# Spreading node values to edges in three bf16 parts instead of float32

**Profiler page.** One profiled execution on the slowest core, in us unless ns is written; L12 is line 12 of the kernel. 1 busy time (PEld: TensorE's weight loads), 2 busy tenths in 40 slices (PEclk: granted clock), 3 DMA queues, 4 the chain that ended last, 5 costly groups with the idle time before them and its releaser, 6 DMA issues. The chain is left out here.

```text
span 10234.6 us, 159905 instructions
## 1 busy us (share of the span) xinstructions
PE 7980.2 (78%) x42704; PEld 5943.4 (58%) x42743; DVE 4696.9 (46%) x12866; ACT 1497.5 (15%) x2199; POOL 3633.0 (35%) x3461
## 2 busy tenths in 40 slices
PE   0466206666666569999889999989999969995999
PEld 0355103333432235555589999979999955553555
DVE  7777615555554422222256666656666650103011
ACT  2122001111111110100022222212222210000000
POOL 0777775555532000000065555545556510000000
PEclk9877657777766679999955555556556569997999
DMA  0222002222212146777521111111111126663666
GB/s 14 61 71 69 17 14 73 74 74 73 72 64 55 49 124 173 189 180 178 139 53 38 38 37 38 36 40 39 38 37 39 38 65 189 190 191 88 191 192 182
DMA packets 871568, 901.04 MB, mean 88 GB/s; under 512 B 421539, under 2 KB 820226, under 8 KB 864867
## 3 DMA queue, kind: packets, MB, share of 16 engines
q1 hardware_dynamic: 753541, 637.16, 22.6%
q0 software_dynamic: 109664, 179.92, 7.8%
q10 hardware_dynamic: 8064, 80.29, 1.9%
HBM read 722.84 MB, written 93.87 MB: 80 GB/s over the span
## 5 line engine op out<-in xcount | busy, mean ns | idle before, releaser
L1886 POOL DMA_INDIRECT d_row_ring<-table_att,src_at x1664 | 1766.6, 1062 | 1369.4 <-SPq L1843 802.1
L776 PE MATMUL psum<-b_hot 128*128 x2860 | 885.9, 454 | 1075.5 <-DVE b_hot L948 1018.4
L2380 PE MATMUL psum<-e_a_ring,e_parts 128*128 128x448 bf16 x8232 | 1579.1, 353 | 83.1 <-DVE e_parts L2462 75.9
L2380 PEld LDWEIGHTS psum<-e_a_ring,e_parts 128*128 128x128 bf16 x8232 | 806.7, 98 | 824.8 <-issue 89.0
L776 PEld LDWEIGHTS psum<-b_hot 128*128 x2860 | 315.6, 110 | 1590.6 <-issue 1463.9
L759 POOL DMA_INDIRECT b_row_ring<-edge_attr,b_entry x896 | 884.8, 987 | 975.4 <-SPq L737 735.3
L1926 PE MATMUL psum<-edges_out,edges_in 128*128 128x132 f32 x4896 | 1171.7, 433 | 22.8 <-DVE edges_out L2123 22.0
L1926 PEld LDWEIGHTS psum<-edges_out,edges_in 128*128 128x128 f32 x4896 | 1098.0, 333 | 28.2 <-DVE edges_out L2123 27.5
L351 POOL DMA_INDIRECT listed<-a_record,a_slot_no x832 | 927.8, 1115 | 341.9 <-issue 273.4
L1911 PE MATMUL psum<-edges_out,edges_in 128*128 128x28 f32 x4896 | 954.3, 359 | 59.1 <-ACT edges_in L1972 33.7
L1911 PEld LDWEIGHTS psum<-edges_out,edges_in 128*128 128x128 f32 x4896 | 934.8, 292 | 82.7 <-issue 58.0
(11 more groups left out here) (414 smaller groups left out, 7899.6 us busy)
## 6 DMA issues: line engine op xcount, KB each, us to landing
e_a_ring<-adjacency SPq DMA_DIRECT2D x1372, 224.0 KB, 2.8
c_a_ring<-adjacency SPq DMA_DIRECT2D x686, 224.0 KB, 2.9
adjacency<-b_line ACTq DMA_DIRECT2D x49, 1568.0 KB
a_cum<-edge_attr SPq DMA_DIRECT2D x103, 512.0 KB
d_row_ring<-table_att,src_at POOLq DMA_INDIRECT x1664
b_row_ring<-edge_attr,b_entry POOLq DMA_INDIRECT x896
listed<-a_record,a_slot_no POOLq DMA_INDIRECT x832
e_a_left<-adjacency_left SPq DMA_DIRECT2D x28, 224.0 KB, 3.2
```

The source lines that it names most:

```text
L776: mm = nc.tensor.matmul(ps[:, v, :], hot[:, at, j, 0:P].rearrange("p a f -> p (a f)"), hot[:, at, j, P + v * WIN:P + (v + 1) * WIN].rearra ...
L1886: pool.indirect_dma_start(out=row_ring[:, u % 4, g, :], out_offset=None, in_=table_att[layer], in_offset=bass.IndirectOffsetOnAxis(ap=src_ ...
L2380: mm = nc.tensor.matmul(psum[:, 2 * (turn % 2) + v, 0:WIN], parts[:, piece, s, :], a_ring[:, s % SEVEN, v * WIN:(v + 1) * WIN], start=(s = ...
```

**Timings so far.**

| | before |
|---|---|
| median of 3 runs | 10230.54 us (10212.95 to 10238.89) |
| profiled execution: time, span | 10236.32 us, 10234.6 us |
| PE, PEld, DVE, ACT, POOL busy | 7980.2, 5943.4, 4696.9, 1497.5, 3633.0 us |
| spread product (L1919, PE) | 836.0 us in 4896 records, 16 in a unit: 306 units, first at 5150.6 us, last at 8298.3 us |
| rank product (L1911), gather product (L1926), PE | 954.3 us, 1171.7 us |

**Computes.**

```python
def _gat_conv(x, W, a_src, a_dst, bias, src, dst, n_nodes):
    H, C = a_src.shape
    h = (x @ W).reshape(n_nodes, H, C)
    s_src = jnp.einsum('nhc,hc->nh', h, a_src)
    s_dst = jnp.einsum('nhc,hc->nh', h, a_dst)
    e = s_src[src] + s_dst[dst]
    e = jnp.where(e > 0, e, NEG_SLOPE * e)
    e_max = jax.ops.segment_max(e, dst, num_segments=n_nodes)
    e_exp = jnp.exp(e - e_max[dst])
    denom = jax.ops.segment_sum(e_exp, dst, num_segments=n_nodes)
    alpha = e_exp / denom[dst]
    msg = alpha[:, :, None] * h[src]
    out = jax.ops.segment_sum(msg, dst, num_segments=n_nodes)
    return out.reshape(n_nodes, H * C) + bias
```

**Modification.** The node values are split into three bf16 parts whose sum is exact: the logits once per layer (`to_parts`), the peaks in each unit. The spread multiplies bf16 by bf16, with 24 columns where there were 8, and `shift` first adds the three parts with a reduction. `from_dst` is kept in bf16 and `is_dst_b` moves into the room that this frees. `peak` releases the spread after the last part is made.

```diff
-            is_dst, from_dst = (flat_in[:, k * 3 * G * P:(k + 1) * 3 * G * P].rearrange("p (u g f) -> p u g f", u=3, g=G)
-                                for k in range(2))
+            is_dst = flat_in[:, 0:3 * G * P].rearrange("p (u g f) -> p u g f", u=3, g=G)
+            from_dst = flat_in[:, 3 * G * P:3 * G * P * 3 // 2].bitcast(BF16).rearrange("p (u g f) -> p u g f", u=3, g=G)
...
-            is_dst_b = sbb("is_dst_b", [P, 3, G, P], BF16)
+            is_dst_b = flat_in[:, 3 * G * P * 3 // 2:6 * G * P].bitcast(BF16).rearrange("p (u g f) -> p u g f", u=3, g=G)
...
-            to_edge = sbb("to_edge", [P, 3, 2, HEADS])
+            to_parts = sbb("to_parts", [P, NT + 1, HEADS, 3], BF16)
+            to_rest = sbb("to_rest", [P, NT + 1, HEADS])
+            to_edge = sbb("to_edge", [P, 3, 2, HEADS, 3], BF16)
...
-                        mm = nc.tensor.matmul(ps_spread[:, c, :, :].rearrange("p w f -> p (w f)"), from_dst[:, h, c, :],
-                                              to_edge[:, h, :, :].rearrange("p w f -> p (w f)"), start=True, stop=True)
+                        mm = nc.tensor.matmul(ps_spread[:, c, :], from_dst[:, h, c, :],
+                                              to_edge[:, h, :, :, :].rearrange("p w f k -> p (w f k)"), start=True, stop=True)
...
-                    B.by(V.tensor_copy(to_edge[:, h, 0, :], mine))
+                    B.by(V.tensor_copy(to_edge[:, h, 0, :, :], mine_parts))
...
-                    V.tensor_tensor(to_edge[:, h, 1, :], logit[:], now, ALU.max).then_inc(s_me, 1)
-                    dve.wait_ge(s_me, at + 1)
-                    B.by(V.tensor_tensor(drop[:, h, :], now, to_edge[:, h, 1, :], ALU.subtract))
+                    B.by(V.tensor_tensor(peaks[:], logit[:], now, ALU.max))
+                    B.settle(dve)
+                    B.by(V.tensor_copy(to_edge[:, h, 1, :, 0], peaks[:]))
+                    B.by(V.tensor_tensor(drop[:, h, :], now, peaks[:], ALU.subtract))
                     B.settle(dve)
                     dve.sem_inc(s_drop, 1)
-                    B.by(V.tensor_copy(now, to_edge[:, h, 1, :]))
+                    B.by(V.tensor_tensor(peak_rest[:], peaks[:], to_edge[:, h, 1, :, 0], ALU.subtract))
+                    B.by(V.tensor_copy(now, peaks[:]))
+                    B.settle(dve)
+                    B.by(V.tensor_copy(to_edge[:, h, 1, :, 1], peak_rest[:]))
+                    B.settle(dve)
+                    V.tensor_tensor(to_edge[:, h, 1, :, 2], peak_rest[:], to_edge[:, h, 1, :, 1], ALU.subtract).then_inc(s_me, 1)
...
-                    C.by(V.tensor_tensor(raw[:], rows_at(code[1])[:, :, FEAT:], ps_spread[:, :, 0, :], ALU.add))
+                    C.by(V.tensor_reduce(spread_sum[:].rearrange("p g w f -> p (g w f)"),
+                                         ps_spread.rearrange("p g (w k) -> p (g w) k", k=3), AX_X, ALU.add))
+                    C.settle(dve)
+                    C.by(V.tensor_tensor(raw[:], rows_at(code[1])[:, :, FEAT:], spread_sum[:, :, 0, :], ALU.add))
...
-                    C.by(V.tensor_tensor(raw[:], raw[:], ps_spread[:, :, 1, :], ALU.subtract))
+                    C.by(V.tensor_tensor(raw[:], raw[:], spread_sum[:, :, 1, :], ALU.subtract))
```

More of the change, by code:

```diff
@@ L1750, in gnn_kernel @@
             logit = sbb("logit", [P, HEADS])
-            to_edge = sbb("to_edge", [P, 3, 2, HEADS])
+            to_parts = sbb("to_parts", [P, NT + 1, HEADS, 3], BF16)
+            to_rest = sbb("to_rest", [P, NT + 1, HEADS])
+            to_edge = sbb("to_edge", [P, 3, 2, HEADS, 3], BF16)
+            peaks = sbb("peaks", [P, HEADS])
+            peak_rest = sbb("peak_rest", [P, HEADS])
+            spread_sum = sbb("spread_sum", [P, G, 2, HEADS])
             drop = sbb("drop", [P, 3, HEADS])
@@ L1760, in gnn_kernel @@
             y = [sbb(f"y{i}", [P, 4, D]) for i in range(2)]
-            turned = [is_dst_b[:, i, :, :].bitcast(F32).rearrange("p g f -> p (g f)").rearrange("p (j f) -> p j f", f=P)
+            turned = [flat_in[:, G * P * (9 + i) // 2:G * P * (10 + i) // 2].rearrange("p (j f) -> p j f", f=P)
                       for i in range(2)]
@@ L1810, in gnn_kernel @@
             ps_slots = [psum[:, 2 + h, 0:G * WITH].rearrange("p (g s) -> p g s", g=G) for h in range(3)]
-            ps_spread = psum[:, 6, 0:G * 2 * HEADS].rearrange("p (g w f) -> p g w f", g=G, w=2)
+            ps_spread = psum[:, 6, 0:G * 2 * HEADS * 3].rearrange("p (g k) -> p g k", g=G)
             ps_out = psum[:, 7, 0:FEAT]
@@ L2044, in _ @@
                 n_pass, last = passes_of(dve)
-                A, B, C, E_ = Stage(s_A, 2), Stage(s_B, 8), Stage(s_C, 3), Stage(s_E, 1)
+                A, B, C, E_ = Stage(s_A, 2), Stage(s_B, 12), Stage(s_C, 4), Stage(s_E, 1)
                 def rows_at(batch):
@@ L2076, in peak @@
                     mine = to_logit[:, one, :].rearrange("p a f -> p (a f)")
+                    mine_parts = to_parts[:, one, :, :].rearrange("p a f k -> p (a f) k")
                     dve.wait_ge(s_slots, at + 1)
@@ L2166, in _ @@
                     st4.by(V.tensor_tensor(all_logit[:], every, to_logit[:, 0:NT, :], ALU.add))
+                    st4.by(V.tensor_copy(to_parts[:, :, :, 0], to_logit[:]))
+                    st4.settle(dve)
+                    st4.by(V.tensor_tensor(to_rest[:], to_logit[:], to_parts[:, :, :, 0], ALU.subtract))
+                    st4.settle(dve)
+                    st4.by(V.tensor_copy(to_parts[:, :, :, 1], to_rest[:]))
+                    st4.settle(dve)
+                    st4.by(V.tensor_tensor(to_parts[:, :, :, 2], to_rest[:], to_parts[:, :, :, 1], ALU.subtract))
                     st4.settle(dve)
```

**Estimate beforehand.** TensorE was taken to bound the attention stage: 306 units, each 0.70 us shorter on average, save 214 us, less a few us for splitting node values once per layer. Forecast 10020 us, range 9900 to 10130.

**Outcome.** Run time went down by 1.7%.

The kernel after the change takes 10053.51 us (median of 4 runs, 10049.04 to 10055.42) against 10223.14 us before: ratio 0.9832, 95% interval 0.9815 to 0.9849. That is 170 us less, inside the predicted range and 34 us above the predicted time.

A forecast was written before the change was run, and what follows sets the result against it.

The forecast's parts named there:

- TensorE bounds the stage, and a wait of 2.76 us from spread to rank is the floor that stays: Attention stage: TensorE busy 492.97 of 500 us; compare and widening after the gather keep the rank product 2.76 us behind the spread.
- A unit at the lower clock falls from 11.12 to 9.80 us: Slow attention unit: spread to rank falls from 4.08 to 2.76 us, the 7.04 us to the next spread stay.
- A unit at the higher clock keeps 9.06 us, so the mean falls by 0.70 us: Fast attention unit already shows the wait and gains nothing; at the same mix the mean is 9.43 us, saving 214 us.
- The spread falls to about 1 us: Spread on TensorE: 16 float32 records become 8 in bf16, about 1 us, so some 2.4 us leave TensorE.
- VectorE's added work costs nothing: Four small operations and a reduction, about 1.2 us a unit, 1.5 with waits, run beside rank and gather; none counted.
- The other side, VectorE's round as the limit: Longer chain to the peak makes VectorE's round the limit at 10.4 us a unit: 83 us more, about 10315 us; slower 0.03.

**Why the prediction was right in direction and 34 us short.**

**The main cause.** The change makes the attention stage 174 us shorter, not the 715 us by which the spread product shrank (836.0 to 121.3 us), because the rank product cannot start until the next one-hot block is compared on VectorE and widened on ScalarE, and the compare waits for the gather product to end. From spread to rank took 3.44 us on average before and takes 2.79 us; most of the rest turned into TensorE idle time, 397.6 us after 25.5 us before the transposes and 115.6 us after 59.1 us before the rank product. Shown by doubling: with the bf16 spread multiplied twice, 62.6 us more work, the kernel took 10031.8 us against 10053.5 us, and the idle time before the transposes fell by 60.4 us. That the end of the gather product holds the compare back is read from the waits, 268.0 us of VectorE from 5200 to 8000 us; with this wait moved away, others took its place.

**TensorE bounds the stage, and a wait of 2.76 us from spread to rank is the floor that stays.** Right. The unit read in the timeline after the change has exactly 2.76 us, with a spread of 0.41 us, a compare of 1.23 us that starts when the gather is over, and a widening of 1.04 us behind it. After the change TensorE was busy 417.23 us of a 500 us window, and most of the rest is the wait for this chain (from 5200 to 8000 us 360.0 us before the transposes and 73.5 us for the widening, of 491 us idle).

**A unit at the lower clock falls from 11.12 to 9.80 us.** Right: 9.82 us in the timeline, and no regular unit inside the stage above 10 us, where 146 of 302 took 11.1 us before.

**A unit at the higher clock keeps 9.06 us, so the mean falls by 0.70 us.** This is the step that failed. It took half of the units fast and half slow, each with its own length, which gives 10.09 us before and 9.43 after, a fall of 0.66 us; the 0.70 us came from setting 9.43 against 10.13 us, a mean from a count of records in which some are missing. The measured mean fell from 10.06 to 9.51 us, 0.55 us, and 306 x 0.55 = 168 us. So 0.07 us of the miss lie in the starting mean. The other 0.08 us lie behind the start of the rank product: from there to the next spread a unit was to keep its length, and it took 6.72 us on average after 6.62 us, while from spread to rank the fall was 0.65 us as forecast. The cause is where the higher clock falls. The granted clock is the same (0.59 for 0.58), and over the 302 units whose four products stand in the record it was at the higher level for 526 us before and 502 us after. But of this time 36 us fell on waits ahead of the transposes and the rank product before and 250 us after, and 154 us on the rank product before and 90 us after. These 64 us less are about what the rank product grew by, from 954.3 to 1015.8 us. A third of the units (100 of 302) took 9.75 to 10 us, and the others 9.35 us on average, not 9.06.

**The spread falls to about 1 us.** Mis-sized: eight bf16 records took 0.41 us where the estimate came from eight transposes of 128 columns at the lower clock. It made no difference: multiplied twice, 0.63 us a unit, the spread was still hidden behind the compare's 1.23 us. A median weight load of the spread fell from 333 to 104 ns, and there are half as many. The Trainium skill, in "TensorE: Matmul & The Clock Gate", section "Weight-path perf modes — Fast Weight Load (FWL) and DoubleRow", says that fast weight loading comes on by itself for 128 weights whose type is not FP32; the two medians agree with it.

**VectorE's added work costs nothing.** Right. With one part of each value alone, without the splits of the peak and the reduction, VectorE was busy 323.04 us of a 500 us window for 369.76, and the kernel took 10067.1 us against 10053.5 us. The size was put at about 1.2 us a unit, where four operations of 164 ns and one of 386 ns make 1.04 us; the busy time of VectorE in a mean unit, an estimate from its share of the window, rose from 6.17 to 7.03 us.

**The other side, VectorE's round as the limit.** It did not come about, but the next limit is near. With the compare moved ahead of the gather's end the kernel took 9976.1 us, 77 us less, not the 300 us that TensorE's order alone would give: VectorE's wait for the gather product (268.0 us) turned mostly into a wait for the rows of the indirect gathers (195.8 us). TensorE's waits before the transposes and the rank product did not fall (448.7 us without the move, 473.9 us with it), and what became shorter is the rank product, 1015.8 to 916.8 us, at a granted clock of 0.64 for 0.59. The same move without the change made the kernel slower, 10299.5 us against 10231.2 us. So this one wait is worth little by itself after the change and nothing before it.

**What to carry to other kernels.**

Before pricing a shorter step by its busy time, look for what else has to happen between the step before it and the step after: here a compare and a widening ran beside the spread, and only the part of the spread that outlasted them could be won. Where units of two clocks alternate, read the floor from the faster one, since the slower one hides it, and do not keep the faster unit's length: ask which operations the fast stretch will cover afterwards. Doubling the shortened step is a cheap way to see whether it still lies on the path. When a wait is taken from one engine, look for the gain at the engine on the path: here VectorE waited less and TensorE did not.

**What was not expected of the hardware.**

With idle time taken away from TensorE its granted clock was lower. Without the change, the early compare raised TensorE's busy time from 492.97 to 496.05 of 500 us, the granted clock went from 0.58 to 0.55, and the kernel became 68 us slower with the same instructions of computation. After the change the early compare went with less busy time and a higher clock, 404.64 us and 0.64 for 417.23 us and 0.59. Busy time alone does not order the clocks, though. The change itself took some 400 us of busy time from the 2800 us between 5200 and 8000 us (2710.64 to 2308.78 us), and the clock there was 0.59 with and without it; multiplying the spread twice added busy time (2344.21 us) and the clock was higher, 0.61. Products at a lower clock also take longer, so a busy share is in part the effect of the clock; which way the cause runs is not shown. The two levels behind these means are 1.2 and 2.4 GHz, and in the float32 stage the engine was at the lower one most of the time although the record calls it almost always busy.

The Trainium skill, in "TensorE: Matmul & The Clock Gate", section "What's actually happening", says that the array is throttled by default and that activity releases the throttle. If the recorded busy time were that activity, the early compare without the change should have been granted more, and it was granted less (0.55 for 0.58); the doubled spread agrees with the rule (0.61 for 0.59).
